# Attention: the negated maximum as a contraction row of q instead of matmuls of its own

## The diff under test

The negated maxima of a batch are kept in FP32. TensorE transposes them in two halves of 8 heads (`turn_max`) into free columns of the bank `av`, VectorE scales each half by 1/32768 into an FP16 row tile (`shrink`), and SyncE sends it by DMA into one more row of the stacked q (`max_row`), against which k has a row of the constant 32768. The matmuls that added the maxima are gone. The second half of the transposed scores now comes two slots back, the first half one slot back but at the end of the slot; weighing is three slots back and the output projection four. The statistics are copied once a group instead of once a batch, the order on each engine is rearranged, and the context of the next group is loaded earlier.

```diff
 MASK_K, MASK_Q = -60000.0, 60000.0
+MAX_K = 32768.0
 TILE = 256
...
-    k.q_st = [a.sb(f"q_st{i}", [KROWS + 1, KT, QUADS, 2, GT], F16) for i in range(2)]
+    k.q_st = [a.sb(f"q_st{i}", [KROWS + 2, KT, QUADS, 2, GT], F16) for i in range(2)]
     k.v_hi = [a.sb(f"v_hi{i}", [P, GB, H, DK + 1], F16) for i in range(2)]
...
 def attention(nc, k, t, layer):
...
     masked = layer == 0
-    ROWS = KROWS + 1 if masked else KROWS
+    SCORE = KROWS + 1 if masked else KROWS
+    ROWS = SCORE + 1
     NREP = 9 + (1 if masked else 0)
...
         p_hi, p_lo = a.sb("p_hi", [P, 2, 4, 512], F16), a.sb("p_lo", [P, 2, 4, 512], F16)
-        neg_mx = a.sb("neg_mx", [P, 2, H], BF16)
+        neg_mx = a.sb("neg_mx", [P, 2, H], F32)
+        rows = a.sb("rows", [H // 2, 2, 2, S], F16)
         rden = a.sb("rden", [P, 2, H], F32)
...
         ot_hi, ot_lo = a.sb("ot_hi", [P, KT, S], F16), a.sb("ot_lo", [P, KT, S], F16)
-        st6, agg = a.sb("st6", [P, 2, 6], F32), a.sb("agg", [P, 2, 2], F32)
+        st6, agg = a.sb("st6", [P, 2, 6], F32), a.sb("agg", [P, GB, 2], F32)
         v_eps, tmp = a.sb("v_eps", [P, B], F32), a.sb("tmp", [P, B], F32)
...
         kept = [a.sem(f"kept_{n}") for n in ("q", "k")]
+        consts, mx_full, mx_done = a.sem("consts"), a.sem("mx_full"), a.sem("mx_done")
+        row_in = [[a.sem(f"row_in{i}{j}") for j in range(2)] for i in range(2)]
         s_full, s_max, centred = a.sem("s_full"), a.sem("s_max"), a.sem("centred")
...
-                def place(gr):
+                def place_q(gr):
                     h, par = gr
...
                                          src[odd]).then_inc(placed[par], 16)
+                def place_k(gr):
+                    h, par = gr
                     keep(gr, 1)
...
+                def max_row(gr, bi, half):
+                    h, par = gr
+                    n = GB * (2 * h + par) + bi
+                    hold(sp, mx_done, 2 * n + half + 1, k.held[0])
+                    sp.dma_start(q_st[par][ROWS - 1:ROWS, half, :, :, bi * S:(bi + 1) * S]
+                                 .rearrange("r q o n -> r (q o) n"), rows[:, bi % 2, half, :])\
+                        .then_inc(row_in[half][bi % 2], 16)
                 def project(gr):
...
                         load_ctx(gr)
-                    place(gr)
+                    sp.wait_ge(consts, 2)
+                    place_q(gr)
+                    place_k(gr)
+                    if masked:
+                        load_ctx((0, 1))
                 def both(nxt, cur, prev, after):
-                    if nxt is not None:
-                        project(nxt)
+                    for s in range(GB):
+                        staged(max_row, cur, prev, s, 1, 1)
+                        if nxt is not None and s == 1:
+                            place_q(nxt)
+                        if nxt is not None and s == 2:
+                            place_k(nxt)
+                        staged(max_row, cur, prev, s, 0, 0)
+                        if masked and after is not None and s == 3:
+                            load_ctx(after)
...
                 def both(nxt, cur, prev, after):
...
                         for j in range(1, 4):
-                            staged(low_probs, cur, prev, s, 1, j)
-                            if j == 1 and s == 0 and masked and nxt is not None:
-                                ctx_low(nxt)
+                            staged(low_probs, cur, prev, s, 2, j)
+                        if s == 0 and masked and nxt is not None:
+                            ctx_low(nxt)
                         if s == 1 and after is not None:
...
                             mm = nc.tensor.matmul(score[j % 2][:, i * S:(i + 1) * S],
-                                                  q_st[par][:, c, quad, odd, bi * S:(bi + 1) * S],
-                                                  k_st[par][:, c, quad, bi * S:(bi + 1) * S], start=True, stop=True)
+                                                  q_st[par][0:SCORE, c, quad, odd, bi * S:(bi + 1) * S],
+                                                  k_st[par][0:SCORE, c, quad, bi * S:(bi + 1) * S],
+                                                  start=True, stop=True)
                         mm.then_inc(s_full, 1)
...
                 def scores_t(gr, bi, banks):
...
                     n = GB * (2 * h + par) + bi
-                    if banks[0] == 0:
-                        pe.wait_ge(s_max, 4 * n + 4)
+                    half = banks[0] // 2
+                    pe.wait_ge(row_in[half][bi % 2], 16 * (2 * (2 * h + par) + bi // 2 + 1))
                     for j in banks:
...
                             c, quad, _ = head(4 * j + 2 * pair)
-                            nc.tensor.matmul(out[:, pair * 2 * S:(pair + 1) * 2 * S],
-                                             k_st[par][:, c, quad, bi * S:(bi + 1) * S],
-                                             q_st[par][:, c, quad, :, bi * S:(bi + 1) * S],
-                                             start=pair == 0, stop=False, skip_group_check=True)
-                            for odd in range(2):
-                                i = 2 * pair + odd
-                                mm = nc.tensor.matmul(out[:, i * S:(i + 1) * S],
-                                                      neg_mx[:, n_par(bi), 4 * j + i:4 * j + i + 1].to_broadcast([P, P]),
-                                                      k.ident_bf[:], start=False, stop=True, skip_group_check=True)
+                            mm = nc.tensor.matmul(out[:, pair * 2 * S:(pair + 1) * 2 * S],
+                                                  k_st[par][:, c, quad, bi * S:(bi + 1) * S],
+                                                  q_st[par][:, c, quad, :, bi * S:(bi + 1) * S],
+                                                  start=True, stop=True)
                         mm.then_inc(st_full, 1)
...
                 def n_par(bi):
...
                     wait_pos(pe, o_done, n)
+                    pe.wait_ge(mx_done, 2 * min(n + 3, B) if isinstance(n, int) else 2 * (n + 3))
                     for j in range(4):
...
+                def turn_max(gr, bi, half):
+                    h, par = gr
+                    n = GB * (2 * h + par) + bi
+                    pe.wait_ge(s_max, 4 * n + 2 * half + 2)
+                    wait_pos(pe, o_done, n - 2)
+                    wait_pos(pe, mx_done, 2 * n + half)
+                    nc.tensor.transpose(av[0:H // 2, 3 * S:4 * S], neg_mx[:, bi % 2, 8 * half:8 * half + 8], k.ident[:])\
+                        .then_inc(mx_full, 1)
                 def both(nxt, cur, prev, after):
...
                         staged(scores, cur, prev, s, 0, (0, 1))
-                        staged(scores_t, cur, prev, s, 1, (0, 1))
-                        staged(turn_o, cur, prev, s, 3)
-                        staged(weigh, cur, prev, s, 2)
+                        staged(turn_max, cur, prev, s, 1, 1)
+                        staged(scores_t, cur, prev, s, 2, (2, 3))
+                        staged(turn_o, cur, prev, s, 4)
                         if s == 0 and nxt is not None:
                             turn_x(nxt)
+                        staged(weigh, cur, prev, s, 3)
                         staged(scores, cur, prev, s, 0, (2, 3))
...
                             project_step(nxt, s)
-                        staged(scores_t, cur, prev, s, 1, (2, 3))
+                        staged(turn_max, cur, prev, s, 0, 0)
+                        staged(project_o, cur, prev, s, 4)
+                        staged(scores_t, cur, prev, s, 1, (0, 1))
                         if s == 0:
                             project_step(nxt, s)
-                        staged(project_o, cur, prev, s, 3)
+                pe.wait_ge(consts, 2)
                 drive(nc.tensor, project, both)
...
                 def both(nxt, cur, prev, after):
                     for s in range(GB):
-                        staged(exponentials, cur, prev, s, 1, (0, 1))
-                        staged(turned, cur, prev, s, 3)
+                        staged(exponentials, cur, prev, s, 2, (2, 3))
+                        staged(turned, cur, prev, s, 4)
                         if s > 0:
...
                             x_hi(nxt)
-                        staged(exponentials, cur, prev, s, 1, (2, 3))
+                        staged(exponentials, cur, prev, s, 1, (0, 1))
                         if s == 0:
...
             def _(dve):
+                for i in range(2):
+                    nc.vector.memset(k_st[i][KROWS:ROWS], MAX_K).then_inc(consts, 1)
                 row_rstd(nc, dve, k, v_eps, tmp, step, root)
                 def take_lo(g, f, out, hi, bias=None):
...
+                def shrink(gr, bi, half):
+                    h, par = gr
+                    n = GB * (2 * h + par) + bi
+                    dve.wait_ge(mx_full, 2 * n + half + 1)
```

(28 more changed lines are left out.)

## What the kernel has to compute

```python
def attention(x, ctx, mask, Wq, bq, Wk, bk, Wv, bv, Wo, bo, g):   # layer 0: no bq, bk, bv; layer 1: no mask
    q, k, v = heads(layernorm(x) @ Wq.T + bq), heads(ctx @ Wk.T + bk), heads(ctx @ Wv.T + bv)
    scores = einsum('bhqd,bhkd->bhqk', q, k) / sqrt(16)
    scores = where(mask, -inf, scores)
    attn = softmax(scores, axis=-1)
    out = einsum('bhqk,bhkd->bhqd', attn, v)
    return x + tanh(g) * (merge_heads(out) @ Wo.T + bo)
```

## The kernel as it stood

| what | value |
|---|---|
| time, median of 3 runs (lowest to highest) | 1541.98 us (1540.22 to 1543.38) |
| the profiled execution: its time, its span | 1544.36 us, 1542.6 us |
| mean granted TensorE clock | 0.934 of full |
| busy share: TensorE, VectorE, ScalarE, GpSimd | 87%, 63%, 61%, 41% |
| transposed scores run, layers 0 and 1 together | from 80.3 to 847.1 us |
| 200 to 250 us (attention, layer 0), busy of 50 us: TensorE, VectorE, ScalarE, GpSimd | 47.74, 42.58, 36.25, 29.25 us; clock 0.97 |
| 700 to 750 us (attention, layer 1), busy of 50 us: TensorE, VectorE, ScalarE, GpSimd | 47.91, 41.67, 34.21, 26.61 us; clock 0.98 |

### Profiler output for the unedited kernel

The page is one execution under the profiler, slowest core; times in us unless marked ns, Lnnn a source line. Parts: engine busy times, 40 slices in busy tenths (PEclk is TensorE's granted clock), DMA queues, the critical chain, the costliest instruction groups (busy, mean ns, idle before and its releaser), DMA issues. The chain is left out here.

```text
span 1542.6 us, 40372 instructions
## 1 busy us (share of the span) xinstructions
PE 1344.6 (87%) x14068; PEld 1077.4 (70%) x14068; DVE 971.0 (63%) x2216; ACT 947.4 (61%) x1899; POOL 631.9 (41%) x480
## 2 busy tenths in 40 slices
PE   0489899977999956989999569999799999999997
PEld 0277778865666634777778446666588888888886
DVE  8278788976666744877889875555344444444443
ACT  2276677745777733666678356666466666666664
POOL 6255666521555541655556307710022222323222
PEclk9899999966999977999999579999899999999998
DMA  7445453303500005433342129976787778878782
GB/s 219 96 97 100 102 118 84 71 1 113 159 0 0 0 7 110 91 71 70 70 97 44 55 84 316 311 251 201 256 245 216 239 225 236 236 232 239 218 247 69
DMA packets 125910, 215.78 MB, mean 140 GB/s; under 512 B 17060, under 2 KB 106854, under 8 KB 113767
## 3 DMA queue, kind: packets, MB, share of 16 engines
q1 hardware_dynamic: 110240, 197.28, 44.2%
q0 software_dynamic: 14304, 16.93, 5.8%
q10 hardware_dynamic: 1256, 0.03, 0.1%
HBM read 149.14 MB, written 66.89 MB: 140 GB/s over the span
## 5 line engine op out<-in xcount | busy, mean ns | idle before, releaser
L413 POOL TENSOR_TENSOR att_p_lo<-att_p_f,att_p_hi 128x512 f16<-128x512 f32 x192 | 223.9, 1185 | 222.1 <-ACT att_p_hi L652 222.1
L1572 POOL DMA_INDIRECT out<-exp_y,exp_dest x78 | 120.9, 1550 | 330.5 <-issue 292.9
L1653 ACT ACTIVATE exp_h_f<-exp_hid,exp_b 128x256 f32<-128x256 f32 x312 | 148.1, 475 | 161.2 <-PE exp_hid L264 129.4
L1702 DVE TENSOR_TENSOR exp_h_lo<-exp_h_f,exp_h_hi 128x256 f16<-128x256 f32 x312 | 129.7, 426 | 166.3 <-ACT exp_h_hi L1655 166.3
L718 DVE TENSOR_REDUCE att_neg_mx<-att_score 128x4 bf16<-128x512 f32 x256 | 163.9, 682 | 40.9 <-PE att_score L498 40.9
L651 ACT ACTIVATE att_p_f<-att_score_t 128x512 f32<-128x512 f32 x256 | 154.5, 603 | 30.4 <-PE att_score_t L520 29.8
L262 PE MATMUL exp_hid<-exp_xt_hi,exp_w 128*128 128x256 f16 x624 | 171.1, 274 | 1.9 <-DMA exp_w<-w_split 1.9
L263 PE MATMUL exp_hid<-exp_xt_lo,exp_w 128*128 128x256 f16 x624 | 171.1, 274 | 0.0
L262 PE MATMUL exp_out<-exp_w,exp_h_hi 128*128 128x256 f16 x624 | 170.7, 274 | 0.3 <-DVE exp_h_lo L1702 0.2
L264 PE MATMUL exp_hid<-exp_xt_hi,exp_w 128*128 128x256 f16 x624 | 171.0, 274 | 0.0
L264 PE MATMUL exp_out<-exp_w,exp_h_lo 128*128 128x256 f16 x624 | 170.4, 273 | 0.0
(11 more groups left out here) (266 smaller groups left out, 3963.4 us busy)
## 6 DMA issues: line engine op xcount, KB each, us to landing
exp_w<-w_split SPq DMA_DIRECT2D x78, 1024.0 KB, 5.2
qk<-att_qk SPq DMA_DIRECT2D x32, 512.0 KB, 5.1
disp_raw<-L_w SPq DMA_DIRECT2D x16, 1024.0 KB, 8.9
w_split<-disp_cut SPq DMA_DIRECT2D x16, 1024.0 KB, 5.2
early_q_st<-qk SPq DMA_DIRECT2D x96, 128.0 KB, 4.3
att_k_st<-qk SPq DMA_DIRECT2D x48, 256.0 KB, 4.1
sorted<-ffn_blank SPq DMA_DIRECT2D x1, 10140.0 KB, 33.8
exp_xg<-sorted SPq DMA_DIRECT2D x39, 260.0 KB, 3.7
```

Of the source, the lines that this page charges most:

```text
L413: nc.gpsimd.tensor_tensor(p_lo[:, bi % 2, j, :], p_f[:, j, :], p_hi[:, bi % 2, j, :], ALU.subtract).then_inc(plo_done[1], 1)
L1653: nc.scalar.activation(h_f[:, f % SLOTS, :], hid[f % SLOTS][:, 0:TILE], ACT.Gelu_apprx_tanh, bias=b1[par][:, f:f + 1])
```

## Forecast, written ahead of the run

The prediction took TensorE to bound both attention layers, with VectorE close to binding at the new pace. From 1542 us, -29 us in the batches and +11 us once a layer gave 1524 us; it predicted 1523 us, range 1500 to 1548 us.

## Measured

New time over old: 1.111, so slower.

The kernel became slower: 1715.66 us (median of 4 runs, 1709.95 to 1715.98) against 1542.68 us before; the ratio is 1.111, 95% interval 1.108 to 1.114. The profiled execution has a span of 1713.9 us and a mean granted TensorE clock of 0.883, where before had 1542.6 us and 0.934.

A forecast was written before the change was run, and what follows sets the result against it.

The forecast's parts named there:

- TensorE sets the pace in both layers: Both attention layers: TensorE, busy 47.7 of 50 us, sets the pace at 8.3 us a batch; VectorE is busy 42.6.
- The removed matmuls are worth 56 us, and the transposes cost 13 us: TensorE, 64 batches: dropping two matmuls a pair saves 56 us, two FP32 transposes a batch add 13 us; net -43 us.
- The new wait of the weighing behind the VectorE copy eats 0.2 to 0.3 us a batch: Weighing waits for the second copy behind two maxima of 0.68 us; loses 0.2 to 0.3 us a batch, leaving -29 us.
- The transfer of the row has a slot to land and is hidden: The row's DMA into stacked q has about a slot, 8 us, to land, so it was taken as hidden.
- The pipeline drains 4 us later in all: Layer ends: a pipeline half to one slot deeper drains about 2 us later, 4 us in all.
- The memsets cost 3.5 us a layer: Once a layer, ahead of the rows' scale: two more memsets cost 3.5 us for both, 7 us in two layers.
- The strongest way to the other side: Loop maxima, transpose, copy, weighing stalls TensorE about 1 us a batch: 1572 us; slower by over 0.2% given 0.17.

## Afterwards

### Why the prediction was wrong

The prediction was 1523 us, faster; the kernel takes 1716 us. The main cause of the slowdown is the way of the maxima through `av`, the PSUM bank that the weighing also uses. With only the transposes, the VectorE copies and the two waits of that bank added to the changed order, the time went from 1563 to 1696 us, +133 us. With the row added to that as well (its memsets, its transfer and the wait for it) it was 1718 us; with the row and without the bank 1624 us. So of the 155 us that the whole chain costs, the bank takes 133 us if it comes first and 94 us if it comes second, and the row 22 or 61 us: the two hide behind each other in part. The order alone costs 21 us, and the removed matmuls give back 2 us. These differences are taken between the same kernels, so they add up to the measured 173 us by construction, within the rounding.

The two waits that the bank adds carry no data: the transpose waits for VectorE's division because the division reads the bank, and the weighing waits for VectorE's copy because the copy reads it. TensorE stands 51 us for the first and at least 22 us for the second in the changed kernel. No run gave the transposes a bank of their own.

Point by point, each with the prediction's step in a few words:

- TensorE sets the pace in both layers. It was read from busy shares of 95% in one stretch before. No run contradicts it for the kernel before, but it does not carry over. The changed kernel with the removed matmuls, two for each pair of heads, put back as ballast that adds zeros takes 1718 us instead of 1716 us: once the chain is there, the work that was taken away comes in for nothing, and TensorE stands idle 114 of 624 us even so.
- The removed matmuls are worth 56 us, and the transposes cost 13 us. A transpose took 0.12 us of the stream at the higher clock and 0.17 us at the lower, so it was sized about rightly as issue time. The gain was not collected: 2 us with the chain in the bank and 7 us without it (1617 against 1624 us).
- The new wait of the weighing behind the VectorE copy eats 0.2 to 0.3 us a batch. This is the step that failed. The place was seen and mis-sized, and its larger twin was not seen: the transpose of the first half waits for the division, which VectorE does behind two maxima (2.35 us in one turn, 51 us in all). The bank's two users must alternate, four handovers a batch: weighing, division, transpose and copy of one half, transpose and copy of the other. Each handover crosses to an engine that works in order with other things in front, here two maxima of 1.28 us together. The steady part of a layer grew from 241 and 248 us to 309 and 313 us, 2.1 us for each of 64 batches. When VectorE merely divided and copied before its maxima, and TensorE transposed the second half before the scores, 79 us came back (1637 us) with every wait still in place. The waits are there to keep two engines out of one bank: the Trainium skill, PSUM — Partial Sum Buffer, "PSUM bank collisions raise a hardware error", states that two engines in the same bank and the same 32 partitions at once raise an error even at disjoint columns. No run here shows it, since every run that shares the bank keeps the waits. The transposed maxima lie in other columns than the weighing, and that is why the coupling is easily overlooked in the diff.
- The transfer of the row has a slot to land and is hidden. It was mostly so with the bank in the way: of the row's 22 us there, 15 us lie ahead of the first maxima, where the memsets are, and 7 us in the layers. Without the bank it was not: 43 of the 61 us lie in the layers. The row is sent from a queue that works in order: it stands behind SyncE's holds for the stores of q and k, and behind the loads of q. A matmul stood 4.17 us for one row of 2 KB that was issued right behind six loads of q.
- The pipeline drains 4 us later in all. It was 23.7 us; the changed order alone gave 15 us of that.
- The memsets cost 3.5 us a layer. They took 3.47 us each, 6.9 us a layer, and with the breaks before them VectorE was held up longer: the first maxima come 7.1 and 5.6 us later than with the changed order alone. The rate of a zero fill, which the profile lists as `uint32`, was taken over to 32768 in `f16`, where the same time buys half of the elements.
- The strongest way to the other side was that the loop stalls TensorE by about 1 us a batch, for 1572 us. The mechanism was right and the size too small: it was worked out for one of the two waits, and against a gain from the removed matmuls that was not collected.

The lower clock (0.84 in the layers instead of 0.96) goes with the standing still. The Trainium skill, TensorE: Matmul & The Clock Gate, "Part 1: The HAM clock gate (the "warmup" mystery)", states that the clock is throttled by default and that activity releases it. The trace agrees as far as it goes, with the two levels of 1.2 and 2.4 GHz: 512-column matmuls started 0.43 us apart after a wait of 2.35 us, and 0.21 us apart further on in the same unbroken work. Putting the ballast in raised the clock from 0.84 to 0.90, and without the bank from 0.87 to 0.95, and in neither case did the kernel become faster; but the ballast is work of its own and can hide what the clock gives. With the ballast in and only the bank's chain added to the changed order, the layers grew by 125 us: TensorE stood idle 62 us more and was busy 63 us longer, at a clock of 0.90 instead of 0.97 and with 128 transposes more. How much of the 63 us is the clock stays open, since no run held the clock and changed nothing else.

What also stays open is how the 61 us of the row without the bank divide. TensorE's direct waits for it are 30 us and 15 us lie ahead of the first maxima. In that kernel the copies read SBUF instead of PSUM and took VectorE 42 us longer in all, so the 61 us may be too much, and the 94 us of the bank that comes second too little.

### What to carry to other kernels

Before work is moved off the busiest engine, follow the new data through every engine and every bank that it passes, and count handovers per iteration; each can cost all that the receiving engine has in front of it (here two maxima, 1.28 us) and not the 0.27 us of the copy alone. Where waits keep the engines apart by bank, a result that passes through a bank with another user joins that user's loop even when the columns are disjoint. A quick test of what removed work was worth is ballast: here the removed matmuls put back cost 2 us of 1716. Read the clock beside it, as it rose from 0.84 to 0.90 in that test. And look at what ended a wait before naming it: 26 us that the list put down to the maxima had ended 0.10 us after the division, at each of 12 places.

### What the runs showed of the hardware

A memset of 2 partitions by 4096 FP16 elements to 32768 took VectorE 3.47 us, and so did one of 1 partition in layer 1 (3.472 us) and one in the setup that the profile lists as 96 by 4096 `uint32` zeros. So 1 or 2 partitions cost as much as 96:

```profile
39.20 3.47 DVE L720 MEMSET att_k_st<- 2x4096 f16 x1 [1.18 <-PEq L145]
43.47 3.47 DVE L720 MEMSET att_k_st<- 2x4096 f16 x1 [0.80 <-issue]
```

The small copy of 8 by 128 elements, from a tile in SBUF, took 0.20 us alone but 1.13 us and 0.96 us when it started beside a subtraction of GpSimd, and it ended less than 0.1 us after that subtraction's end (167.62 + 1.16 and 178.25 + 1.15). In the kernel with ballast and no transposes the 61 copies beside which GpSimd did nothing took 0.20 to 0.21 us; 61 of the 67 that met a GpSimd instruction took over 0.4 us, up to 1.84 us, and each of these ended within 0.1 us of the end of one. Two of them:

```profile
167.62 1.16 POOL L442 TENSOR_TENSOR att_p_lo<-att_p_f,att_p_hi 128x512 f16<-128x512 f32 x1
167.72 1.13 DVE L769 TENSOR_SCALAR att_rows<-keep_ident 8x128 f16<-8x128 f32 x1
...
178.25 1.15 POOL L442 TENSOR_TENSOR att_p_lo<-att_p_f,att_p_hi 128x512 f16<-128x512 f32 x1 [9.47 <-ACT att_p_hi L691]
...
178.51 0.96 DVE L769 TENSOR_SCALAR att_rows<-keep_ident 8x128 f16<-8x128 f32 x1
```

From PSUM the same copy took 0.27 us at all 128 places of the changed kernel, 0.268 us at least and 0.280 us at most, though GpSimd worked beside 72 of them.
